# Last graph layer: projections as three products of 16-bit halves instead of one 32-bit product

## The edit

Features and weights of the last layer are each split into two 16-bit floats, upper and lower, after a scaling by a power of two or by `stretch`. ScalarE writes the uppers (`turned_up`, `weights_up`), VectorE the lowers (`turned_low`, `weights_low`), in place of VectorE's copy of the turned tile. Each 32-bit product becomes three 16-bit products into the same PSUM sums: upper with upper, and upper with lower in both ways. The value weights are split in the last ten steps of layer three, half a matrix at a time, the others between the tiles of the value part. The scaling of the logarithms moves from the value part to the key and query part, and scratch regions move. Two semaphores are merged into a third (left out below, as are the declarations of names).

```diff
@@ -32,6 +32,7 @@
 EPS, KEPS = 1e-5, 1e-6
 NEG = -1e30
 HS = 2048.0
+SCALED = 1.0 / (HS * 512.0)
 EXACT16 = 2048.0
 RING = 4
 TINY = 1e-30
@@ -144,6 +145,7 @@
         w_most = sb("w_most", [128, 3])
         w_all = sb("w_all", [128, 3])
         fit = sb("fit", [128, 3])
+        stretch = sb("stretch", [128, 3])
         unit = sb("unit", [128, 4])
         rden = sb("rden", [128, TILES])
         head_sum = sb("head_sum", [128, 2, HEAD_HALF, DH])
@@ -233,15 +235,16 @@
         o_rows = region(12500, [N])
         mask = cnt[:, :, :].bitcast(BF16)
 
-        hT3 = region(5120, [KD, N])
+        hT_hi, hT_lo = [region(5120 + 2500 * i, [KD, N], F16) for i in range(2)]
+        w16_v, w16_k, w16_q = [[region(o + 1024 * i, [KD, D], F16) for i in range(2)] for o in (G, 10120, 21504)]
         w_v, w_k, w_q = [region(G + 10320 + 2048 * i, [KD, D]) for i in range(3)]
         bn_heads = region(30400, [TILES, 2, 6])
-        k_hi, k_lo, q_hi, q_lo = [region(o, [KD, N], F16) for o in (0, 2500, 21504, 24004)]
+        k_hi, k_lo, q_hi, q_lo = [region(o, [KD, N], F16) for o in (0, 2500, 23552, 26052)]
         v_pair = region(16384, [TILES, H, 2, DH], F16)
         q_both, k_both, k_rest = [[region(10120 + 1875 * b + 625 * i, [N], F16) for b in range(2)] for i in range(3)]
         o_sum = [region(13870 + 250 * i, [2 * ROWS]) for i in range(2)]
         turned = [region(5120 + 2500 * i, [TILES, 4, ROWS], F16) for i in range(2)]
-        row3 = [region(26504 + 1250 * i, [N]) for i in range(ROWS3)]
+        row3 = [region(o, [N]) for o in (28552, 14370, 21504)]
 
         log_last = region(AW - N, [N])
 
...
@@ -605,6 +608,14 @@
                             between()
                 if l < 2:
                     upper_part(l, TILES - 1)
+
+            def weights_up(i, half):
+
+                if half == 0:
+                    act.wait_ge(S["fit_set"], 1)
+                k = slice(KD // 2 * half, KD // 2 * half + KD // 2)
+                act.activation((w16_v, w16_k, w16_q)[i][0][:, k, :], (w_v, w_k, w_q)[i][:, k, :], ACT.Copy,
+                               scale=stretch[:, i:i + 1]).then_inc(S["w16_hi"], 1)
 
             def widen(l, big):
 
@@ -757,21 +768,40 @@
                         acc_out(h - 1)
                     if t == 6 and h + 1 < H:
                         shift_out(h + 1)
+                    if n in (H * TILES - 8, H * TILES - 6):
+                        weights_up(0, (n - H * TILES + 8) // 2)
                 acc_out(H - 1)
             phase_end(act, 3)
             if layers >= 4:
-                relu_norm(3)
-
+                def norm_last(t):
+
+                    act.activation(h_nm[0:ROWS, t, :], x_nm[0:ROWS, t, :], ACT.Relu, bias=nbias[0:ROWS, t:t + 1],
+                                   scale=rstd[0:ROWS, t:t + 1]).then_inc(S["h_made"], 1)
+
+                def turned_up(t):
+
+                    act.wait_ge(S["h_turned"], TILES * 3 + t + 1)
+                    act.mul(hT_hi[:, :, t * ROWS:(t + 1) * ROWS], turn_ps(3, t)[:, 0:KD * ROWS].rearrange("p (k c) -> p k c", k=KD),
+                            HS).then_inc(S["h1_made"], 1)
+
+                take_root(ROWS, 0, TILES)
+                act.wait_ge(S["ln_ready"], LN_BEFORE[3] + 1)
+                for t in range(3):
+                    norm_last(t)
+                turned_up(0)
                 for t in range(TILES):
+                    if t + 3 < TILES:
+                        norm_last(t + 3)
+                    if t + 1 < TILES:
+                        turned_up(t + 1)
                     act.wait_ge(S["v3_full"], t + 1)
-                    if t == 0:
-                        act.wait_ge(S["fit_set"], 1)
                     act.activation(v_pair[0:ROWS, t, :, 0, :], psW[t % 2][0:ROWS, 0:512].rearrange("p (h d) -> p h d", h=H), ACT.Copy,
-                                   scale=fit[0:ROWS, 0:1]).then_inc(S["v3_hi"], 1)
+                                   scale=SCALED).then_inc(S["v3_hi"], 1)
+                    if t in (1, 3, 5, 7):
+                        weights_up(1 + t // 5, t // 2 % 2)
                 for n in range(2 * KD):
                     act.wait_ge(S["proj3_full"], n + 1)
-                    act.activation((k_hi, q_hi)[n // KD][:, n % KD, :], psW[n % 2][:, 0:N], ACT.Copy,
-                                   scale=fit[:, 1 + n // KD:2 + n // KD]).then_inc(S["proj3_1"], 1)
+                    act.activation((k_hi, q_hi)[n // KD][:, n % KD, :], psW[n % 2][:, 0:N], ACT.Copy, scale=SCALED).then_inc(S["proj3_1"], 1)
 
                 def upper(n):
 
...
@@ -1185,12 +1215,20 @@
                     dve.tensor_reduce(w_most[:, i:i + 1], (w_v, w_k, w_q)[i].rearrange("p k n -> p (k n)"), AX, ALU.max,
                                       apply_absolute_value=True).then_inc(S["w_maxed"], 1)
 
+                def weights_low(i, half):
+
+                    dve.wait_ge(S["w16_hi"], 2 * i + half + 1)
+                    k = slice(KD // 2 * half, KD // 2 * half + KD // 2)
+                    hi, lo = (w16_v, w16_k, w16_q)[i]
+                    stt(lo[:, k, :], (w_v, w_k, w_q)[i][:, k, :], stretch[:, i:i + 1], hi[:, k, :], ALU.mult, ALU.subtract).then_inc(S["w16_lo"], 1)
+
                 def set_fit():
 
                     dve.wait_ge(S["w_spread"], 1)
                     done(ts(w_all[:, :], w_all[:, :], float(D), LEAST, ALU.mult, ALU.max))
                     done(dve.reciprocal(fit[:, :], w_all[:, :]))
-                    ts(fit[:, :], fit[:, :], TOP16, None, ALU.mult).then_inc(S["fit_set"], 1)
+                    done(ts(fit[:, :], fit[:, :], TOP16, None, ALU.mult))
+                    ts(stretch[:, :], fit[:, :], float(D), None, ALU.mult).then_inc(S["fit_set"], 1)
                     dve.wait_ge(S["fit_set"], 1)
                     done(tt(unit[:, 3:4], fit[:, 1:2], fit[:, 2:3], ALU.mult))
                     done(ts(unit[:, 1:2], unit[:, 3:4], DH ** 0.5, None, ALU.mult))
@@ -1226,6 +1264,8 @@
                         largest_weight((n - H * TILES + LEAD) // 2)
                     if n == H * TILES - TILES - 1:
                         set_fit()
+                    if n in (H * TILES - 5, H * TILES - 3):
+                        weights_low(0, (n - H * TILES + 5) // 2)
                 heads_stats(0)
                 sums(H - 1, "turned2", H)
                 heads_stats(1)
@@ -1236,25 +1276,33 @@
             if layers >= 4:
                 rsqrt_begin(mv[0:ROWS, :, 1], ROWS, 0, TILES)
                 ln_end(0, TILES)
-                turned_tile(3, 0)
-                turned_tile(3, 1)
+                def turned_low(t):
+
+                    dve.wait_ge(S["h1_made"], TILES * 2 + t + 1)
+                    own = slice(t * ROWS, (t + 1) * ROWS)
+                    stt(hT_lo[:, :, own], turn_ps(3, t)[:, 0:KD * ROWS].rearrange("p (k c) -> p k c", k=KD), HS, hT_hi[:, :, own],
+                        ALU.mult, ALU.subtract).then_inc(S["hT_made"], 1)
+
                 def scaled_logs(t):
 
                     dve.wait_ge(S["log_set"], t + 1)
                     return ts(log_tile(t)[0:ROWS, :], log_tile(t)[0:ROWS, :], unit[0:ROWS, 1:2], LOWEST, ALU.mult, ALU.max)
 
+                turned_low(0)
                 for t in range(TILES):
-                    if t + 2 < TILES:
-                        turned_tile(3, t + 2)
+                    if t + 1 < TILES:
+                        turned_low(t + 1)
                     dve.wait_ge(S["v3_hi"], t + 1)
-                    stt(v_pair[0:ROWS, t, :, 1, :], psW[t % 2][0:ROWS, 0:512].rearrange("p (h d) -> p h d", h=H), fit[0:ROWS, 0:1],
+                    stt(v_pair[0:ROWS, t, :, 1, :], psW[t % 2][0:ROWS, 0:512].rearrange("p (h d) -> p h d", h=H), SCALED,
                         v_pair[0:ROWS, t, :, 0, :], ALU.mult, ALU.subtract).then_inc(S["v3_out"], 1)
-                    scaled_logs(t).then_inc(S["log_set"], 1)
+                    if t in (2, 4, 6, 8):
+                        weights_low(1 + t // 5, (t // 2 - 1) % 2)
                 for n in range(2 * KD):
                     hi, lo = ((k_hi, k_lo), (q_hi, q_lo))[n // KD]
                     dve.wait_ge(S["proj3_1"], n + 1)
-                    stt(lo[:, n % KD, :], psW[n % 2][:, 0:N], fit[:, 1 + n // KD:2 + n // KD], hi[:, n % KD, :],
-                        ALU.mult, ALU.subtract).then_inc(S["proj3_out"], 1)
+                    stt(lo[:, n % KD, :], psW[n % 2][:, 0:N], SCALED, hi[:, n % KD, :], ALU.mult, ALU.subtract).then_inc(S["proj3_out"], 1)
+                    for t in ((2 * n, 2 * n + 1) if n < HEAD_HALF else ()):
+                        scaled_logs(t).then_inc(S["log_set"], 1)
 
                 def lower(n):
 
...
@@ -1721,21 +1769,27 @@
             phase_end(pe, 3)
             if layers >= 4:
                 turn_h(3, 0, 1)
-                pe.wait_ge(S["w_in"], 16 * (5 + 3))
+                pe.wait_ge(S["w16_lo"], 2)
                 for t in range(TILES):
                     pe.wait_ge(S["hT_made"], TILES * 3 + t + 1)
                     if t >= 2:
```

(12 more changed lines are left out.)

## The computation

```python
# layer 3 (index 2): eight heads, scores from source and target, softmax over a node's edges
for h in range(8):
    Wx = x @ Ws[h] + Wb[h]
    s = leaky_relu(Wx[v_tgt] @ a_w[h, :d] + Wx[v_src] @ a_w[h, d:] + a_b[h], 0.2)
    alpha = segment_softmax(s, v_tgt)
    out_h = segment_sum(alpha[:, None] * Wx[v_src], v_tgt)
# layer 4 (index 3): h = relu(layernorm(x))
q, k, v = split(h @ W, [512, 1024], axis=-1)      # W: 512 x 1536; 8 heads of 64
q = q * 64 ** -0.5
aw = einsum('ehf,ehf->eh', q[src], k[dest])
e = exp(aw - segment_max(aw, src)[src])
alpha = e / segment_sum(e, src)[src]
x = x + segment_sum(alpha[:, :, None] * v[dest], src)
```

## Where the time went without the edit

| what | before |
|---|---|
| device time, median of 3 (us) | 1297.7 |
| time of the profiled execution (us) | 1298.53 |
| its span (us) | 1296.8 |
| granted TensorE clock, mean of the span | 0.95 |
| TensorE matmul busy (us, share) | 1171.2 (90%) |
| VectorE busy (us, share) | 923.9 (71%) |
| ScalarE busy (us, share) | 706.4 (54%) |
| 854 to 900 us, values: TensorE, VectorE, ScalarE busy (us of 46) | 45.01, 21.35, 14.03 |
| 900 to 972 us, keys and queries: the same (us of 72) | 66.03, 12.15, 11.70 |
| 815 to 854 us, end of layer three: the same (us of 39) | 29.74, 31.62, 20.31 |

### Its profile

One profiled execution on the slowest core, in us unless ns is written; L12 is line 12 of the kernel. 1 busy time (PEld: TensorE's weight loads), 2 busy tenths in 40 slices (PEclk: granted clock), 3 DMA queues, 4 the chain that ended last, 5 costly groups with the idle time before them and its releaser, 6 DMA issues. The chain is left out here.

```text
span 1296.8 us, 16930 instructions
## 1 busy us (share of the span) xinstructions
PE 1171.2 (90%) x5865; PEld 729.6 (56%) x5865; DVE 923.9 (71%) x1679; ACT 706.4 (54%) x886; POOL 65.3 (5%) x115
## 2 busy tenths in 40 slices
PE   3999959997998977979999999979988999999996
PEld 3666635554884534435445444434545777777775
DVE  5999864104646696878988987844117888888885
ACT  1132277202647666148787776631116777777774
POOL 3000042000001100000000000000000000000000
PEclk8999959998999997979999999989998999999999
DMA  4000000003003000203111100000020111110102
GB/s 149 5 1 1 1 1 1 1 1 129 1 1 90 1 1 1 81 23 140 43 43 43 43 23 3 1 0 1 1 48 2 26 26 26 26 26 4 23 1 79
DMA packets 24769, 36.15 MB, mean 28 GB/s; under 512 B 11874, under 2 KB 13204, under 8 KB 24694
## 3 DMA queue, kind: packets, MB, share of 16 engines
q1 hardware_dynamic: 24694, 35.14, 9.1%
HBM read 26.03 MB, written 2.70 MB: 22 GB/s over the span
## 5 line engine op out<-in xcount | busy, mean ns | idle before, releaser
L58 PE MATMUL wide<-arena 125*125 (+7 forms) x2028 | 487.2, 389 | 33.3 <-DVE arena L874 12.7
L58 PEld LDWEIGHTS wide<-arena 125*125 (+4 forms) x2028 | 270.4, 141 | 226.8 <-issue 144.8
L1688 PE MATMUL wide<-arena 125*65 125x512 f32 (+1 forms) x480 | 182.3, 516 | 0.0
L1304 PE MATMUL wide<-ident,arena 125*125 125x125 f32 (+3 forms) x954 | 130.0, 283 | 14.0 <-ACT arena L600 4.7
L723 ACT ACTIVATE arena<-arena,b 125x1250 f32<-125x1250 f32 x80 | 106.7, 1336 | 61.1 <-PE wide L1688 56.9
L1213 DVE TENSOR_TENSOR arena<-wide,arena 125x1250 f32<-125x1250 f32 x80 | 116.7, 1459 | 31.3 <-PE wide L1678 31.3
L1304 PEld LDWEIGHTS wide<-ident,arena 125*125 125x125 f32 (+3 forms) x954 | 114.7, 185 | 24.6 <-issue 10.6
L783 ACT ACTIVATE arena<-wide 125x1000 f16<-125x1000 f32 x80 | 80.8, 1011 | 80.8 <-PE wide L1304 80.8
L1688 PEld LDWEIGHTS wide<-arena 125*65 125x65 f32 x480 | 63.4, 138 | 101.8 <-issue 95.4
L798 ACT ACTIVATE arena<-arena,neg_max,unit 125x1250 f32<-125x1250 f32 x80 | 114.3, 1429 | 10.5 <-DVE neg_max L1292 10.5
L1265 DVE SCALAR_TENSOR_TENSOR arena<-wide,arena 125x1000 f16<-125x1000 f32 x80 | 95.9, 1198 | 33.5 <-ACT arena L783 33.5
(11 more groups left out here) (244 smaller groups left out, 1224.1 us busy)
## 6 DMA issues: line engine op xcount, KB each, us to landing
arena<-rows_kept SPq DMA_DIRECT2D x16, 625.0 KB, 6.1
arena<-arena SPq DMA_DIRECT2D x40, 156.2 KB, 2.9
arena<-in_L_gnn_W SPq DMA_DIRECT2D x3, 1024.0 KB, 7.6
x_nm<-in_x SPq DMA_DIRECT2D x2, 1250.0 KB
out<-x_nm SPq DMA_DIRECT2D x1, 2187.5 KB
arena<-in_L_gnn_W_l SPq DMA_DIRECT2D x1, 1024.0 KB, 5.8
arena<-in_L_gnn_W_r SPq DMA_DIRECT2D x1, 1024.0 KB, 8.3
arena<-in_L_gnn_Wk SPq DMA_DIRECT2D x1, 1024.0 KB, 5.4
```

Of the source, the lines that this page charges most:

```text
L58: mm = pe.matmul(ps[0:rows, lo:hi], lhsT, rhs[:, lo:hi], start=start, stop=stop, skip_group_check=True)
L1304: return pe.transpose(dst, src, ident[0:k, 0:k])
L1688: m = pe.matmul(psW[1][0:VA, lo:hi], v_gat[0:ROWS, t, h, :], ring[n % RINGS][0:ROWS, lo:hi], start=(t == 0), stop=(t == TILES - 1))
```

## On the chip

The edit saved 1.7% of the run time.

The changed kernel takes 1276.95 us, median of 4 executions (1274.8 to 1277.57), against 1297.95 us beside it: 21.0 us less. The ratio of the means is 0.9827, 95% interval 0.9802 to 0.9852, so about 1.7% faster. The profiled execution took 1277.57 us, its span is 1275.8 us, the granted clock 0.95.

What follows compares the result with a forecast made beforehand. TensorE was taken to set the pace where the change acts. Keys and queries -15.9, value part -8.1 + 4, longer start +1, weight split +1.3: -17.7 us, so 1280 us, range 1273 to 1287.

Steps and rivals of the forecast that it cites:

- The key and query part: Last layer's key and query products: an output takes 6.42 us instead of 8.41, 15.9 us saved.
- The value part: Last layer's value products: up to 8.1 us saved over ten tiles, 4 us of it taken as lost.
- the path from one tile's end: Value part: through ScalarE's steps and VectorE's lower half to the tile after next, 3.2 to 4.4 us.
- The forecast's 3.05 us: Value part: TensorE's work between a tile's end and the tile after next, set against 3.2 to 4.4 us.
- its 3.2 us: Value part: lower end of the 3.2 to 4.4 us estimated from a tile's end to the tile after next.
- a course in which TensorE stays at the pace of its first tile: Value part: tiles take about 6 us instead of 3.87, +21 us, about 1305 us; chance of slower 0.03.
- The small costs: Before the value products: 1 us for the longer start and 1.3 us for the weight split in layer three.
- the value weights' split among the last steps of layer three: Last steps of layer three: the weight split falling there adds 1.3 us.
- the longer start of the last layer: Start of the last layer: becomes longer, adding 1 us.
- The attention loop: Loop behind the changed products: nothing is moved in it, no term in the sum.

## Review

### Why the prediction was right, and which term was mis-sized

**The main cause.** TensorE set the pace of the last layer's products, and a 32-bit product takes about as long as four 16-bit products of the same size. The change sends three. In the key and query part one output took 8.41 us with 32-bit operands, 6.39 us with three 16-bit products in its place and 8.51 us with four: 0.53 us for each pass of 1,250 columns either way. With the fourth product (lower half with lower half) put back, and all the splitting kept, the kernel took 1302.1 us against 1298.06 us before the change: the whole gain is the product that is left out. The 16-bit type as such brings nothing here. What the missing product costs in accuracy is not measured here.

The Trainium skill, "FP8 and Floating Point Precision", section "TensorE Precision Notes", describes a true 32-bit product as four passes of upper and lower parts with each other, so this was to be expected. The measured 8.51 against 8.41 us agrees.

**The key and query part, right.** The prediction took 0.535 us for 1,250 columns of 16-bit operands from another stage and came to 6.42 us an output and 15.9 us saved in all. The outputs came every 6.39 us, and the part shrank by 16.0 us. An eviction takes ScalarE 1.21 us, and it waits 5.18 us for TensorE before each but the first (42.0 us before all eight), so the splitting of outputs is far from the pace.

**The value part, mis-sized.** The prediction gave 8.1 us for it and took 4 us back, since the path from one tile's end through eviction, weight split, normalization and both halves of the turned tile was reckoned at 3.2 to 4.4 us against 3.05 us of TensorE's work. The part shrank by 6.5 us, so 1.6 us were lost and not 4. The path, in the changed kernel's timeline, for the first of the three late tiles:

```profile
866.89 0.59 PE L1352 MATMUL small<-ident,arena 125*128 125x125 f32 x4
867.09 0.60 ACT L798 ACTIVATE arena<-wide 125x512 f16<-125x512 f32 x1 [1.44 <-PE wide L1779]
...
867.58 1.14 ACT L617 ACTIVATE arena<-arena,stretch 128x1024 f16<-128x1024 f32 x1
...
868.62 0.80 ACT L778 ACTIVATE arena<-x_nm,nbias,rstd 125x512 f32<-125x512 f32 x1
869.33 0.57 ACT L784 ACTIVATE arena<-small 128x500 f16<-128x500 f32 x1
...
869.93 0.68 DVE L1283 SCALAR_TENSOR_TENSOR arena<-small,arena 128x500 f16<-128x500 f32 x1 [1.52 <-ACT arena L784]
```

From a tile's end at 866.89 the path runs to the next but one tile's start at 870.67: 3.78 us with a weight split in it, where up to 4.4 was reckoned. From start to start the weight split took 1.04 us of this, the eviction 0.49 (0.20 us behind the tile's end), normalization 0.71, the upper half 0.60, and the lower half 0.74 to the product. Against it stands not 3.05 but 3.46 us: the transposes of two tiles (0.43 each) and the product between (2.60). The forecast's 3.05 us come out as one product and one set of transposes (2.63 + 0.43), so the second set was left out. So a tile is 0.32 us late, and only the three tiles that follow such a split while normalization still goes on: 1.0 us. With the splitting of key and query weights left out, the path was done after 2.68 us, the value part took 32.31 instead of 33.40 us, and no tile after the second was late. So the forecast was wrong that the other steps of the path alone (its 3.2 us) would already hold TensorE up.

The other loss lies where the prediction did not look, at the first tile. Before the change its products took 5.55 us (856.89 to 862.44), after it 5.14 us (858.48 to 863.62): 0.41 us saved, where a later tile saves 0.84 (3.44 to 2.60). The granted clock (PEclk) shows the difference. The kernel before, first tile:

```profile
core 0: us, PE busy (x) PEld busy (x) DVE busy (x) ACT busy (x) POOL busy (x), PEclk, DMA share, GB/s
856.90:862.40 5.50, 5.50 (x8) 2.30 (x9) 0.68 (x1) 4.27 (x7) 0.00 (x0) 0.63 0.00 0
```

The changed kernel, first tile, later tiles, keys and queries:

```profile
858.48:863.60 5.12, 5.12 (x12) 2.73 (x13) 0.68 (x1) 0.31 (x1) 0.00 (x0) 0.50 0.00 0
864.30:891.80 27.50, 27.03 (x138) 17.46 (x137) 16.07 (x21) 17.12 (x27) 0.00 (x0) 1.00 0.00 1
892.00:943.00 51.00, 51.00 (x289) 27.87 (x286) 18.72 (x18) 9.08 (x8) 0.00 (x0) 1.00 0.00 1
```

After a pause of 7.89 us before the transposes, TensorE worked at 0.50 of its clock (1.2 GHz) through the changed kernel's whole first tile, and the four transposes behind it still took 0.67 us instead of 0.43. In the kernel before, after the same pause, the clock rose within the first tile: 0.50 from 856.90 to 860.40 us, 0.97 from 860.90 to 862.40. There TensorE had worked without a wait since its transposes began at 854.97 us; in the changed kernel it waits 0.70 us between the transposes and the first product. Whether that wait made the clock rise later stays open, since no run takes it away. So the first tile and the transposes behind it gave up 0.7 us (0.43 and 0.24). Ten tiles at 0.84 us would have saved 8.4 us; less 0.7 and the 1.1 us of the weight splits, 6.6 us are left, and 6.5 were measured.

The forecast also named a course in which TensorE stays at the pace of its first tile through the whole value part. It did not come: from the second tile on the clock stood at 1.00 (2.4 GHz) to the end of the key and query part, and the three waits between tiles, 0.16 us each in the trace, did not bring it down.

**The small costs, right in size.** For the value weights' split among the last steps of layer three the prediction took 1.3 us, without saying how; that stretch grew by 1.20 us. This is read from the two traces alone, as no run takes that split out. The split comes in two halves, each 1.28 us of VectorE, and the next step of the loop comes late by each:

```profile
825.74 0.75 PE L1724 MATMUL wide<-arena,sel_w 128*125 128x512 bf16 x3 [1.80 <-DVE arena L1251]
...
826.97 1.28 DVE L1223 SCALAR_TENSOR_TENSOR arena<-arena,stretch 128x1024 f16<-128x1024 f32 x1
828.17 1.45 DVE L1251 TENSOR_TENSOR arena<-wide,arena 125x1250 f32<-125x1250 f32 x1
...
829.68 0.75 PE L1724 MATMUL wide<-arena,sel_w 128*125 128x512 bf16 x3 [0.55 <-DVE arena L1251]
```

This step's product starts 3.94 us after the one before it (825.74 to 829.68), where it was 3.22 us before the change (826.03 to 829.25); behind the second half it is 3.55 us instead of 3.16. So 1.1 of the 2.6 us of VectorE's work are seen in the pace, and that the forecast came so near to the sum is partly luck.

For the longer start of the last layer 1 us was taken, 0.68 us came: the turned tile now passes ScalarE and VectorE (0.57 and 0.68 us) where one copy of 0.68 us was. The attention loop was taken as untouched: 326.58 us before, 326.54 us after.

**The sum.** Forecast -17.7 us, measured -21.0 us: 2.4 of the 3.3 us between them are the value part, whose loss was put at 4 us and was 1.6, 0.4 the two small costs, 0.1 the keys and queries, and 0.3 lies ahead of all that the change touches. The scaling of the logarithms, moved out of the value part by the change, was worth 1.1 us: put back there, the value part took 34.48 instead of 33.40 us, since VectorE then reaches a turned tile's lower half too late after two tiles.

### What to carry to other kernels

Where TensorE sets the pace with 32-bit operands, count passes: here three 16-bit products of upper and lower halves took three quarters of the time of one 32-bit product (6.39 against 8.41 us), and the gain is that quarter of the stretch, provided that the splits find room on engines that wait and that the result can do without the product of the lower halves. Where two buffers are used in turn, reckon the path from a tile's end to the start of the tile after next, with everything that the pacing engine does in between, transposes included. Work that isn't bound to a tile, such as splitting a weight, belongs where the engine that does it has slack: the scaling of the logarithms cost 1.1 us in the value part and nothing in the key and query part (57.38 us with it and without).

### What the runs showed of the hardware

An eviction became cheaper by being given its scale as a constant instead of a value per partition: on ScalarE 1302 ns before and 1212 ns after for 128x1250, 687 and 597 ns for 125x512, 90 ns each time; on VectorE 1519 and 1460 ns, and 744 and 692 ns. In the key and query part nothing waited for that; in the value part the eviction is a step of the path that made three tiles late. The Trainium skill, "ScalarE: Activation LUTs", section "What ACT_TABLE_LOAD costs", gives about 93 ns for each operand per partition; the ScalarE rows agree.

The same code took times that differ by more than a microsecond from execution to execution: the first value product began at 858.48 us in the changed kernel's profile and at 860.15 us in that with the fourth product put back, whose code is the same up to there. Differences of a few tenths of a microsecond between kernels are to be read from stretches, not from spans.
